# Attention output of 16 heads: one fp32 product per head and sequence in place of five half-precision products per pair of heads

### What does this kernel compute?

```python
mods = (silu(c) @ ada_w + ada_b)[:, None, :]
m0, m1, m2, m3, m4, m5 = jnp.split(mods, 6, axis=-1)
y = _modulate(_layer_norm(x), m0, m1)
q, k, v = jnp.split(y @ qkv_w + qkv_b, 3, axis=-1)      # then (b, 16 heads, 64, 18)
scores = jnp.einsum('bhqd,bhkd->bhqk', q, k) / math.sqrt(hd)
attn = jax.nn.softmax(scores, axis=-1)
out = jnp.einsum('bhqk,bhkd->bhqd', attn, v)            # the product that the change touches
x = x + m2 * (out.transpose(0, 2, 1, 3).reshape(b, t, d) @ out_w + out_b)
y = _modulate(_layer_norm(x), m3, m4)
x = x + m5 * (gelu(y @ w1 + b1, approximate=True) @ w2 + b2)
```

### Which lines change?

The turned probabilities are kept once as fp32 (`pT`), and the values once as fp32 with one column of ones per head (`vs`, 16 heads x 19). Each tile's product is 32 plain fp32 matmuls, one per head and sequence: a stationary block of 64 x 64 with 19 columns moving through it, at one of four quarters of the array (rows by sequence, columns by head of a pair). DVE's instructions that made the low part of the probabilities (`low_p`) and the rests of the values (`split_v`, `low_v`), and POOL's that made the middle part of the values (`value_mid`), are gone, with the semaphores of these parts. The sequences' results now lie in PSUM banks 0 and 2, and the normalisation has one reciprocal instruction in place of two.

```diff
-    pTh = sb("pTh", [P, HP, P], FP16)
-    pTl = sb("pTl", [P, HP, P], FP16)
-    v1, v2, v3 = ([sb(f"v{n}{j}", [P, HP, 2 * HD + (n == 1)], BF16) for j in range(2)] for n in (1, 2, 3))
-    vr = sb("vr", [P, D])
+    pT = sb("pT", [P, HP, P])
+    vs = [sb(f"vs{j}", [P, H, VW]) for j in range(2)]
...
-        def value_mid(t, p):
-            settle(pool, S["consts"])
-            pool.wait_ge(S["v_r"], at(t + 1))
-            previous(pool, S["pv_mm"], t - 1)
-            pool.tensor_scalar(v2[p][:, :, :], vr[:, :].rearrange("p (a n) -> p a n", a=HP), 1.0, 0.0,
-                               ALU.mult, ALU.add).then_inc(S["v_m"], 1)
...
-            cast(v1[p][:, :, 0:2 * HD], bF[:, 2, 0:D].rearrange("p (a n) -> p a n", a=HP), S["v_h"])
+            cast(vs[p][:, :, 0:HD], bF[:, 2, 0:D].rearrange("p (h d) -> p h d", h=H), S["v_h"])
...
-            cast(pTh[:, 4 * i:4 * i + 4, :], bB[:, i, :].rearrange("p (a n) -> p a n", a=HP // 2), S[f"pT_h{i}"])
+            cast(pT[:, 4 * i:4 * i + 4, :], bB[:, i, :].rearrange("p (a n) -> p a n", a=HP // 2), S[f"pT_h{i}"])
...
-            for taken in ("v_r", "v_h"):
-                previous(pe, S[taken], t)
+            previous(pe, S["v_h"], t)
...
-            pe.wait_ge(S["v_l"], at(t + 1))
-            pe.wait_ge(S["v_m"], at(t + 1))
+            pe.wait_ge(S["v_h"], at(t + 1))
             pe.wait_ge(S[f"pT_h{i}"], at(t + 1))
-            pe.wait_ge(S[f"pT_l{i}"], at(t + 1))
-            for a in range(i * HP // 2, (i + 1) * HP // 2):
-                for n, (p, v) in enumerate(((pTh, v1[par]), (pTh, v2[par]), (pTh, v3[par]), (pTl, v1[par]), (pTl, v2[par]))):
+            for a in range(HP // 2):
+                cols = slice((i * HP // 2 + a) * VW, (i * HP // 2 + a + 1) * VW)
+                for h in range(2):
+                    q = slice(h * N, (h + 1) * N)
+                    head = 2 * (2 * a + i) + h
                     for b in range(2):
                         rows = slice(b * N, (b + 1) * N)
-                        w = v.shape[2]
-                        c = (a if b else a % (HP // 2)) * (2 * HD + 1)
-                        pair = 2 * (a % (HP // 2)) + i
-                        last_ = pe.matmul(bB[:, 2 if b else i, c:c + w], p[rows, a, :], v[rows, pair, :], start=(n == 0),
-                                          stop=(n == 4), skip_group_check=True)
+                        last_ = pe.matmul(bB[q, 2 * b, cols], pT[rows, i * HP // 2 + a, q], vs[par][rows, head, :], start=True,
+                                          stop=True, skip_group_check=True)
...
-            dve.tensor_tensor(r, v, v1[p][:, :, 0:2 * HD], ALU.subtract).then_inc(S["v_r"], 1)
...
-            dve.tensor_tensor(v3[p][:, :, :], vr[:, :].rearrange("p (a n) -> p a n", a=HP), v2[p][:, :, :], ALU.subtract)\
-                .then_inc(S["v_l"], 1)
...
-            dve.tensor_tensor(pTl[:, 4 * i:4 * i + 4, :], bB[:, i, :].rearrange("p (a n) -> p a n", a=HP // 2),
-                              pTh[:, 4 * i:4 * i + 4, :], ALU.subtract).then_inc(S[f"pT_l{i}"], 1)
...
-            for b in range(2):
-                i = dve.reciprocal(sums[:, b, :, :], acc[b][:, :, :, 2 * HD])
-            i.then_inc(S["recip"], 1)
+            dve.reciprocal(sums[:, :, :, :], acc[:, :, :, :, HD]).then_inc(S["recip"], 1)
...
-                    i = dve.tensor_tensor(dst, acc[b][src, :, :, h * HD:(h + 1) * HD],
+                    i = dve.tensor_tensor(dst, acc[src, b, :, :, 0:HD],
```

More of the change, by code:

```diff
@@ L46 @@
 CH = H * SLOT // P
+VW = HD + 1
 MC = FF // P
@@ L196, in program @@
         gate1_out yTh bcg1 bcg2 mod2_out qk_set v_h q_lay k_lay exps0 exps1 pT_h0 pT_h1 oT_h y2T_h gate2_out qk_sq
-        stats aggr scaled normed spread yTl v_r v_l maxed0 maxed1 shifted0 shifted1 pT_l0 pT_l1 recip onormed ospread oT_l
+        stats aggr scaled normed spread yTl maxed0 maxed1 shifted0 shifted1 recip onormed ospread oT_l
         gated resid stats2 aggr2 scaled2 normed2 spread2 y2T_l gated2 resid2 qk_sum qk_mean qk_cent qk_var qk_unit
-        eps1 rstd1 eps2 rstd2 v_m qk_eps qk_rstd qk_g g_made stored
+        eps1 rstd1 eps2 rstd2 qk_eps qk_rstd qk_g g_made stored
     """.split()}
@@ L408, in slot_1a @@
             row_scale(t, 1, S["eps2"], S["rstd2"], S["aggr2"])
-            value_mid(t + 2, 0)
             if mlp is not None:
@@ L420, in slot_1b @@
             row_scale(t + 1, 1, S["eps2"], S["rstd2"], S["aggr2"])
-            value_mid(t + 3, 1)
         def slot_2a(s, back, layout, entry, mlp):
@@ L433, in slot_2a @@
             hidden(s, 6)
-            if entry is not None:
-                value_mid(t + 2, 0)
             row_scale(t, 1, S["eps2"], S["rstd2"], S["aggr2"])
@@ L459, in _ @@
         row_scale(0, 0, S["eps1"], S["rstd1"], S["aggr"])
-        value_mid(0, 0)
         row_scale(1, 0, S["eps1"], S["rstd1"], S["aggr"])
-        value_mid(1, 1)
         steps(pool, (slot_1a, slot_1b, slot_2a, slot_2b), last, wanted)
@@ L859, in pv @@
         def pv(t, par, i, mlp):
+            settle(pe, S["consts"])
             pe.wait_ge(S["gate1_out"], at(t + 1))
@@ L1299, in head_norm_end @@
                 .then_inc(S["qk_g"], 1)
[L1301 to L1306, removed]
-            dve.tensor_tensor(r, v, v1[p][:, :, 0:2 * HD], ALU.subtract).then_inc(S["v_r"], 1)
-        def low_v(t, p):
-            dve.wait_ge(S["v_m"], at(t + 1))
-            dve.tensor_tensor(v3[p][:, :, :], vr[:, :].rearrange("p (a n) -> p a n", a=HP), v2[p][:, :, :], ALU.subtract)\
-                .then_inc(S["v_l"], 1)
         def lay_k(t):
@@ L1334, in shift @@
             dve.tensor_tensor(p, z, m.unsqueeze(2).to_broadcast([P, H // 2, N]), ALU.subtract).then_inc(S[f"shifted{i}"], 1)
-        def low_p(t, i):
-            dve.wait_ge(S[f"pT_h{i}"], at(t + 1))
-            dve.tensor_tensor(pTl[:, 4 * i:4 * i + 4, :], bB[:, i, :].rearrange("p (a n) -> p a n", a=HP // 2),
-                              pTh[:, 4 * i:4 * i + 4, :], ALU.subtract).then_inc(S[f"pT_l{i}"], 1)
         def low_y(t):
@@ L1359, in normalise @@
         def normalise(t):
-            w = 2 * HD + 1
             dve.wait_ge(S["pv_mm"], at(t + 1))
-            acc = (bB[:, 0:2, 0:HP * w // 2].rearrange("p i (a n) -> p i a n", n=w),
-                   bB[:, 2, 0:HP * w].rearrange("p (i a n) -> p i a n", i=2, n=w))
+            acc = bB[:, 0:3:2, 0:HP * VW].rearrange("p b (i a n) -> p b i a n", i=2, n=VW)
             sums = rsum[:, :, :].rearrange("p b (i a) -> p b i a", i=2)
-            for b in range(2):
-                i = dve.reciprocal(sums[:, b, :, :], acc[b][:, :, :, 2 * HD])
-            i.then_inc(S["recip"], 1)
+            dve.reciprocal(sums[:, :, :, :], acc[:, :, :, :, HD]).then_inc(S["recip"], 1)
             dve.wait_ge(S["recip"], at(t + 1))
@@ L1401, in slot_1a @@
             aside(s, 4)
-            low_p(t, 0)
             lay_k(t + 1)
-            low_p(t, 1)
             moments_one(s, entry, 2)
@@ L1418, in slot_1a @@
             aside(s, 1)
-            split_v(t + 2, 0)
             if entry == 1:
@@ L1422, in slot_1a @@
             low_y2(s, 0)
-            low_v(t + 2, 0)
             if entry == 1:
@@ L1428, in slot_1b @@
             t = t_of(s, 0)
-            low_p(t + 1, 0)
             lay_k(t + 2)
-            low_p(t + 1, 1)
             moments_one(s, entry, 3)
@@ L1443, in slot_1b @@
             shift(t + 2, 1)
-            split_v(t + 3, 1)
             norm_two(s, back, 1)
             aside(s, 3)
-            low_v(t + 3, 1)
             if mlp is not None:
@@ L1564, in _ @@
             dve.memset(t_[:, D + 2 * TAIL:3 * P], 1.0)
-        for v in v1:
-            i = dve.memset(v[:, :, 2 * HD:2 * HD + 1], 1.0)
+        for v in vs:
+            i = dve.memset(v[:, :, HD:VW], 1.0)
         i.then_inc(S["consts"], 1)
@@ L1590, in _ @@
         weights_out(0)
-        split_v(0, 0)
-        low_v(0, 0)
         modulation(0, 4)
@@ L1602, in _ @@
             shift(0, i)
-        split_v(1, 1)
-        low_v(1, 1)
         steps(dve, (slot_1a, slot_1b, slot_2a, slot_2b), last, wanted, before)
```

### What did one profiled run look like?

One profiled execution on the slowest core, in us unless ns is written; L12 is line 12 of the kernel. 1 busy time (PEld: TensorE's weight loads), 2 busy tenths in 40 slices (PEclk: granted clock), 3 DMA queues, 4 the chain that ended last, 5 costly groups with the idle time before them and its releaser, 6 DMA issues.

```text
span 801.2 us, 21956 instructions
## 1 busy us (share of the span) xinstructions
PE 685.6 (86%) x8507; PEld 596.3 (74%) x8507; DVE 570.6 (71%) x1340; ACT 351.6 (44%) x666; POOL 340.8 (43%) x492
## 2 busy tenths in 40 slices
PE   3984498999999999988678697989899898989787
PEld 1563366898999999888667695878788686878677
DVE  3547545787877878787578678788888888878540
ACT  1333324556556464665144254443525344453421
POOL 4000001534434342615457156484646575573504
PEclk9988659999999999998798786999989898989879
DMA  8060404000000000000020000000000000000000
GB/s 211 11 229 2 101 1 149 2 3 2 0 0 1 0 0 0 0 0 2 1 84 2 1 2 2 16 2 2 15 0 15 0 15 0 15 0 13 3 4 28
DMA packets 11191, 18.68 MB, mean 23 GB/s; under 512 B 2010, under 2 KB 9150, under 8 KB 11140
## 3 DMA queue, kind: packets, MB, share of 16 engines
q1 hardware_dynamic: 11140, 17.98, 7.6%
HBM read 15.59 MB, written 2.36 MB: 22 GB/s over the span
## 4 chain that ended last, share of the span: by engine, by line
PE 43%; DVE 15%; issue 8%; ACT 5%; POOL 5%; DVEq 0%; POOLq 0%; ACTq 0%
PE bankM L928 11%; PE bankF L765 9%; PE bankM L913 6%; PE bankB L856 3%; PE bankB L765 2%; PE bankB L771 2%; PE bankB L876 2%; DVE prob L1334 2%; PE bankF L790 2%; DVE mx L1328 2%; DVE ys L1240 2%; PE bankB L848 1%; DVE os L1374 1%; PE bankM L923 1%; POOL rq L379 1%
## 5 line engine op out<-in xcount | busy, mean ns | idle before, releaser
L913 PE MATMUL bankM<-y2T,W 128*128 128x256 f32 x1008 | 154.3, 297 | 8.4 <-ACT gl L585 7.6
L913 PEld LDWEIGHTS bankM<-y2T,W 128*128 128x128 f32 x1008 | 132.8, 195 | 12.1 <-ACT gl L585 10.0
L370 POOL TENSOR_SCALAR ve<-mv 128x1 f32<-128x1 f32 x64 | 18.1, 283 | 229.5 <-DVE mv L1228 227.7
L395 POOL TENSOR_TENSOR hl<-gl,hh 128x256 fp32r<-128x256 f32 x144 | 108.5, 753 | 12.0
L765 PE MATMUL bankF<-Wqkv,yT 128*128 128x288 f32 x672 | 104.2, 309 | 7.9 <-DVE yT L1264 7.6
L765 PEld LDWEIGHTS bankF<-Wqkv,yT 128*128 128x128 f32 x672 | 97.3, 199 | 11.0 <-issue 10.8
L928 PE MATMUL bankM<-W2h,hh 128*128 128x288 f32 x288 | 103.9, 361 | 0.0
L928 PE MATMUL bankM<-W2l,hh 128*128 128x288 f32 x288 | 90.7, 315 | 0.0
L928 PE MATMUL bankM<-W2h,hl 128*128 128x288 f32 x288 | 90.2, 313 | 0.0
L379 POOL TENSOR_TENSOR rq<-s,half 128x32 f32<-128x32 f32 x16 | 89.1, 5566 | 1.3
L393 POOL TENSOR_SCALAR hh<-gl 128x256 fp32r<-128x256 f32 x144 | 60.8, 422 | 60.2 <-issue 47.7
(11 more groups left out here) (126 smaller groups left out, 1426.3 us busy)
## 6 DMA issues: line engine op xcount, KB each, us to landing
rawC<-in_L_cond_w_dram SPq DMA_DIRECT2D x2, 1296.0 KB
X<-in_x_dram SPq DMA_DIRECT2D x4, 576.0 KB, 8.4
rawA<-in_L_cond_w_dram SPq DMA_DIRECT2D x4, 576.0 KB
out_dram<-X SPq DMA_DIRECT2D x16, 144.0 KB, 1.7
X<-in_L_cond_ada_w_dram SPq DMA_DIRECT2D x2, 648.0 KB
rawA<-in_L_cond_w_mod_dram SPq DMA_DIRECT2D x2, 648.0 KB
rawA<-in_L_cond_qkv_w_dram SPq DMA_DIRECT2D x2, 432.0 KB
rawA<-in_L_cond_w_dram SPq DMA_DIRECT2D x6, 144.0 KB
```

The lines of the kernel that those rows point to most:

```text
L370: pool.tensor_scalar(ve[n][:, :], mv[n][:, 1:2], EPS, None, ALU.add).then_inc(eps_sem, 1)
L395: pool.tensor_tensor(hl[:, c, :], gl[:, c % 3, :], hh[:, c, :].bitcast(F32), ALU.subtract)\
L913: i = pe.matmul(bM[:, c % 2, 0:2 * P], W1[:, a, c * P:(c + 1) * P], y2T[:, b, :], start=(n == 0), stop=(n == len(PASSES) - 1))
```

### How fast was the old version?

| what | value |
|---|---|
| time, median of 3 runs | 807.29 us (802.9 to 807.87) |
| the profiled execution's own time | 802.98 us |
| its span in the profile | 801.2 us |
| PE busy (matmuls) | 685.6 us, 86% |
| PE weight loads (beside the matmuls) | 596.3 us, 74% |
| DVE busy | 570.6 us, 71% |
| ACT busy | 351.6 us, 44% |
| POOL busy | 340.8 us, 43% |
| chain that ended last, by engine | PE 43%, DVE 15%, issue 8%, ACT 5%, POOL 5% |

### What happened to the run time?

Faster: a run takes 0.52% less time than it did.

The changed kernel takes 798.27 us (median of 20 runs, 796.17 to 801.45); the kernel before took 802.65 us in 20 runs beside it. The ratio is 0.9948, 95% interval 0.993 to 0.9965: faster, by half a per cent. The profiled execution took 797.29 us, with a span of 795.5 us.

A forecast was written before the change was run, and what follows sets the result against it. The prediction took TensorE as the limit in layer one and, with nothing full in layer two, a chain passing between TensorE and DVE. Savings of 9 us and 18 us, together 27 us, gave 780 us, range 757 to 800 us.

The forecast's parts named there:

- TensorE's clock, put at nothing: Layer two: the prediction's sum has no term for a change in TensorE's clock.
- Layer one: TensorE counts and DVE's relief is hidden: Layer one, TensorE the limit: only its cheaper product counts, 32 halves at 0.27 us each, 9 us.
- TensorE's product costs 0.35 us a half in place of 0.62, which saves 0.27 us: Half a tile's product on TensorE: 16 fp32 matmuls replace 40, priced from the scores at 0.35 us, saving 0.27 us.
- upper bound of 0.55 us: Half a tile's new product on TensorE: four rounds on quarters, at the scores' 0.136 us a round, take at most 0.55 us.
- Layer two: half of the 36 us of DVE's work, 18 us, comes off the end: Layer two, 16 tiles: 36 us of DVE work go, half counted, 18 us, since the chain leaves DVE.
- The other side, quarters that do not overlap, with 889 us: TensorE's product: without overlap 2.2 us a half, adding 100 us, ending near 889 us; slower by over 1% given chance 0.06.

### Why was the prediction wrong?

The prediction was 780 us, with a range of 757 to 800 us: faster, by 27 us. The kernel took 798.27 against 802.65 us: faster, by 4.4 us. The time is inside the range, but the gain is a sixth of the forecast one.

**The main cause.** The change is two changes, and they nearly cancel. The relief of DVE alone (the parts of the probabilities and values no longer made, the five old half-precision products kept in number and shape) brought the kernel to 784.56 us, 16.8 us faster. The new fp32 product alone (the parts still made and waited for) brought it to 821.79 us, 20.5 us slower; with the relief in place it costs 13.7 us (784.56 to 798.27). The product costs through TensorE's clock: in each step of layer two the clock falls to its low level when TensorE waits for the softmax at the end of the first half. With the old product it was back after 6.8 us in the steady steps, while with the new one in the same kernel it stayed low for 13.7 us. From 400 us to the end the clock was low for 92 us in the kernel before and for 111 us in the changed one, 80 us with the relief alone and 128 us with the product alone. When TensorE was given filling work in those waits, so that from 400 us on the clock was low for 12 and 16 us only, the changed kernel took 773.2 us and the old product with the same relief took 772.37 us: the difference of 13.7 us between the two products was gone. In the steps where both products had the same low stretch, of 10.2 us, the steps were as good as equal without filling too (45.2 and 45.5 us).

**The step that failed: TensorE's clock, put at nothing.** The sum was 9 us for a cheaper product on TensorE in layer one and 18 us for half of DVE's work in layer two. It has no term for the clock: the granted 0.93 stood in the row that the prediction read for layer two, and it was taken to stay as it was, without a reason, while it depends on what TensorE does in the stretch, and the change replaces just that. The runs showed a cost of 13.7 us in that place, in the unrelieved kernel 20.5 us.

**Layer one: TensorE counts and DVE's relief is hidden.** Right for its steady steps. TensorE was busy 97.1 of 100 us there after the change too, and a step of two tiles fell only from 37.1 to 36.6 us although DVE lost 3.9 us of work in it. That is 4 us in eight steps at most; the rest of the 11 us that the changed kernel was ahead when layer two began was won at the start and in the passage between the layers, for which the sum had no term.

**TensorE's product costs 0.35 us a half in place of 0.62, which saves 0.27 us.** Wrong in size. A half measured 0.53 us in layer one (1.05 us for a tile), so that it saves about 0.1 us: 3 us for the 32 halves of layer one where 9 were counted. The price was read from the scores as 64 matmuls in 1.09 us, but the 64 are records of the trace: the code has 32, and each plain fp32 matmul stands there twice. The new product also has 32 matmuls and 64 records for a tile. Counted in records its price is 1.05 / 64 = 16.4 ns against 17.0 ns in the scores, so that the smaller number of columns (19 against 64), on four parts of the array in place of eight, gave next to nothing. That the measured half lies just below the upper bound of 0.55 us is luck: the bound came from eight rounds of matmuls where there are four. And the price holds at the high level of the clock alone. At the low one the new product takes 1.91 us a tile in place of 1.12, the old one 1.43 in place of 1.18. The Trainium skill says in "FP8 and Floating Point Precision", section "TensorE Precision Notes", that true fp32 takes four passes through the array; the trace here shows two records for a matmul, and no run shows the passes.

**Layer two: half of the 36 us of DVE's work, 18 us, comes off the end.** Near in size, by luck. The relief alone was worth 16.8 us, but in the whole kernel: of the 18.0 us between the two profiled spans, 9.5 us were won before the first product of layer two and 8.5 us after it. With TensorE's waits filled in both kernels the change was worth 24.5 us (797.68 against 773.2 us), and a step of layer two was 1.7 us shorter (42.6 against about 44.3), 14 us in eight steps. TensorE's wait for the low part of the probabilities, which the change takes away, is 23.9 us there against 12.1 us without filling.

**The other side, quarters that do not overlap, with 889 us.** If 64x64 quarters did not overlap as the scores' smaller parts do, a half would take 2.2 us. That did not happen: it took 0.53 us at the high level of the clock, as many records in the same time as the scores. The real danger lay in the same product's effect on the clock.

**What stays open** is what in the two products makes the clock come back early or late. It is not idle time as the profile counts it: with the new product TensorE was busy 6.80 of 6.80 us at a granted clock of 0.50. It also depends on where in the low stretch the product lies: with DVE relieved, 4 us into it both products had a stretch of 10.2 us, 5 to 6 us into it the old one had 6.8 and the new one 13.7 us. And with three chunks of the MLP's second product moved ahead of the new product the stretch got no shorter (13.7 us in most steps), and the kernel took 809.76 us; there the clock was still low after 6.8 us of large matmuls alone. So the new product need not be what holds the clock down; the old one may be what brings it up. The Trainium skill, "TensorE: Matmul & The Clock Gate", section "What's actually happening", calls the low level the default that activity releases; the traces agree that the clock falls at TensorE's waits (1.51 and 0.74 us just before and at the start of a low stretch of the kernel before), and show it still low with TensorE busy 6.80 of 6.80 us.

### What carries over to other kernels?

Before counting work taken from another engine as gain, look where TensorE's granted clock falls in the repeated step, and treat the instructions that a change puts into that stretch as a cost of their own. A row of busy time cannot show it; the granted clock over one step can, and filling TensorE's waits tells what the clock is worth (25.1 us in the changed kernel, 3.6 us in the kernel before). Price a matmul from trace records with the same count of records, not from the loops of the code, and at both levels of the clock: two products that take 1.12 and 1.18 us at the high one took 1.91 and 1.43 us at the low one.

### What was not expected of the hardware?

Plain fp32 matmuls on parts of the array ran at about the same rate per record in two quite different forms: 16.4 ns for 64x64 blocks with 19 columns, 17.0 ns for 32x64 blocks with 64 columns. At half the clock 80 half-precision records of 64x128 blocks went from 1.18 to 1.43 us, and 64 fp32 records from 1.12 to 1.91 us. And the same step, with the same waits ahead of it, came back to the full clock after 6.8 us or after 13.7 us, depending on which of these two lay 5 to 6 us into its low stretch, although TensorE was busy throughout the added time.
